# Attention and feed-forward layer on eight cores: projection weights through an fp32 staging ring, paired first transposes, and a separate buffer for the last residual

**Profiler page.** The page is one execution under the profiler, slowest core; times in us unless marked ns, Lnnn a source line. Parts: engine busy times, 40 slices in busy tenths (PEclk is TensorE's granted clock), DMA queues, the critical chain, the costliest instruction groups (busy, mean ns, idle before and its releaser), DMA issues.

```text
span 1531.0 us, 27042 instructions; the slowest of 8 cores (1524.6 to 1531.0 us)
## 1 busy us (share of the span) xinstructions
PE 1498.4 (98%) x10136; PEld 733.4 (48%) x10136; DVE 658.5 (43%) x1241; ACT 459.1 (30%) x600; POOL 258.4 (17%) x572
## 2 busy tenths in 40 slices
PE   4999999999999999999999999999999999999998
PEld 3545555555555544444444444444444444444444
DVE  5164454654634355244345344435524434533113
ACT  3365555555556711011111111111101111111111
POOL 2022232333323531010010010011000001000001
PEclk9999999999999999999999999999999999999999
DMA  7835777868865878223333223424323323412002
GB/s 222 163 95 110 139 143 144 181 149 184 135 129 110 281 248 253 80 90 96 91 117 97 69 95 92 111 83 110 91 76 90 97 91 116 93 50 99 0 1 97
DMA packets 130560, 180.55 MB, mean 118 GB/s; under 512 B 65536, under 2 KB 97280, under 8 KB 129024
## 3 DMA queue, kind: packets, MB, share of 16 engines
q1 hardware_dynamic: 112208, 103.83, 27.5%
q0 software_dynamic: 17936, 74.98, 19.1%
q10 hardware_dynamic: 288, 0.01, 0.0%
HBM read 136.85 MB, written 69.21 MB: 135 GB/s over the span
## 4 chain that ended last, share of the span: by engine, by line
PE 97%; DVE 1%; ACT 1%; DMA 1%; issue 1%; POOL 0%; DVEq 0%; SPq 0%; ACTq 0%; POOLq 0%
PE ps L748 22%; PE ps L733 22%; PE ps L804 21%; PE ps L307 14%; PE ps L353 8%; PE ps L406 5%; PE ps L464 3%; PE ps L327 1%; PE ps L460 1%; PE ps L467 1%; PE ps L691 1%; DMA xst<-x_in 1%; ACT xT L279 0%; PE ps L275 0%; ACT wk_sb L234 0%
## 5 line engine op out<-in xcount | busy, mean ns | idle before, releaser
L733 PE MATMUL ps<-x2T,wg_sb 128*128 128x512 bf16 x1536 | 362.7, 379 | 0.0
L748 PE MATMUL ps<-x2T,wu_sb 128*128 128x512 bf16 x1536 | 362.5, 379 | 0.0
L804 PE MATMUL ps<-wd_sb,hsw 128*128 128x512 bf16 x1488 | 322.5, 379 | 0.0
L740 ACT ACTIVATE sgb<-ps 128x512 bf16<-128x512 f32 x192 | 114.6, 598 | 509.8 <-PE ps L733 496.5
L754 DVE TENSOR_TENSOR hsw<-ps,sgb 128x512 bf16<-128x512 f32 x192 | 132.6, 691 | 306.6 <-PE ps L748 306.2
L748 PEld LDWEIGHTS ps<-x2T,wu_sb 128*128 128x128 bf16 x1536 | 150.2, 98 | 181.5 <-issue 0.8
L733 PEld LDWEIGHTS ps<-x2T,wg_sb 128*128 128x128 bf16 x1536 | 150.1, 98 | 180.9 <-issue 0.2
L804 PEld LDWEIGHTS ps<-wd_sb,hsw 128*128 128x128 bf16 x1488 | 145.6, 98 | 175.5
L175 POOL TENSOR_TENSOR small<-small 128x1 f32<-128x1 f32 x127 | 74.0, 583 | 771.5 <-DVE small L173 771.5
L420 ACT ACTIVATE pb<-ps 128x1024 bf16<-128x1024 f32 (+2 forms) x128 | 117.5, 957 | 124.9 <-PE ps L406 124.9
L411 ACT ACTIVATE pb<-ps 128x1024 bf16<-128x1024 f32 x128 | 124.1, 1022 | 55.4 <-PE ps L406 55.4
(11 more groups left out here) (83 smaller groups left out, 1091.1 us busy)
## 6 DMA issues: line engine op xcount, KB each, us to landing
xx<-x_in SPq DMA_DIRECT2D x34, 512.0 KB, 5.7
attn<-attn_d SPq DMA_DIRECT2D x32, 512.0 KB, 4.3
x_d<-xx POOLq DMA_DIRECT2D x32, 512.0 KB, 6.8
x1r<-x_d SPq DMA_DIRECT2D x32, 512.0 KB, 3.3
out<-x1r POOLq DMA_DIRECT2D x31, 512.0 KB, 3.0
xst<-x_in SPq DMA_DIRECT2D x29, 512.0 KB, 5.6
attn_d<-ast SPq DMA_DIRECT2D x58, 256.0 KB, 4.4
wgb_d<-wgT POOLq DMA_DIRECT2D x24, 256.0 KB, 5.4
```

Of the source, the lines that this page charges most:

```text
L733: mm = te.matmul(gp[:, p2], wg_sb[:, hc * 1024 + dc * 128:hc * 1024 + (dc + 1) * 128], xTn[:, dc * 512:(dc + 1) * 512], start=(dc == 0), s ...
L740: tok["sg", g] = AC.sig(ac.activation(sgb[:, p2], gp[:, p2], AF.Silu, scale=DQ))
L748: mm = te.matmul(upp[:, p2], wu_sb[:, hc * 1024 + dc * 128:hc * 1024 + (dc + 1) * 128], xTn[:, dc * 512:(dc + 1) * 512], start=(dc == 0), ...
L804: mm = te.matmul(ys[:, half * 512:(half + 1) * 512], hsw[:, hc * 512 + tt * 128:hc * 512 + (tt + 1) * 128], wd_sb[:, hc * DM + half * 512: ...
```

**Old kernel.**

| quantity | value |
|---|---|
| time before, median of 3 runs | 1533.03 us (1532.2 to 1534.08) |
| time of the profiled execution | 1532.12 us |
| its span on the slowest core | 1531.0 us |
| spans of the 8 cores | 1524.6 to 1531.0 us |
| TensorE (PE) busy | 1498.4 us, 98% |
| VectorE (DVE) busy | 658.5 us, 43% |
| ScalarE (ACT) busy | 459.1 us, 30% |
| GpSimd (POOL) busy | 258.4 us, 17% |
| mean granted TensorE clock, all cores | 0.997 to 0.999 |
| share of PE in the chain that ended last | 97% |

**Task.**

```python
q, k, v = (heads(ln(x) @ W.T + b) for W, b in ((Wq, bq), (Wk, bk), (Wv, bv)))
# query blocks 0 and last attend to all keys; every other block attends to
# its neighbours, the first block and the last block
x = x + ln(attention(q, k, v))
h = silu(ln(x) @ w_gate.T / 127) * (ln(x) @ w_up.T / 127)
x = x + ln(h @ w_down.T / 127)
```

**Patch.** All three projection weights are now loaded as fp32 by the SyncE queue, in pieces of 512 KB, into six places: the four slots of `wst` and the two halves of `xx`. The key eighths 0 to 4 are cast by ScalarE, 5 to 7 by VectorE, the eight value pieces by VectorE, the query eighths by ScalarE (0 to 3 behind the last `k_group`, 4 to 7 in the first four slots of the attention loop). The GpSimd DMAs that cast are gone. In the start-up order, the transposes of tiles 2 and 3, and of 4 and 5, are issued side by side, those of 2 and 3 ahead of `k_half(0, 1)`; the casts of the key eighths on ScalarE stand earlier or later than they did, and `k_half(0, 3)`, `(1, 3)` and `(2, 3)` come before the transposes of tiles 6 and 7. The loads of x tiles 8 to 10 are issued together behind the first weights. The residual of the last row tile is read into `xx[:, 0:DM]`.

```diff
--- before.py
+++ after.py
@@ -181,8 +181,6 @@
 
     d_x = [Dma(nc, "d_x%d" % i) for i in range(6)]
     d_xt = [Dma(nc, "d_xt%d" % i) for i in range(4)]
-    d_wq = [Dma(nc, "d_wq%d" % i) for i in range(4)]
-    d_wv = [Dma(nc, "d_wv%d" % i) for i in range(2)]
     d_small, d_pc = Dma(nc, "d_small"), Dma(nc, "d_pc")
     d_bv = Dma(nc, "d_bv")
     d_as = [Dma(nc, "d_as%d" % i) for i in range(3)]
@@ -198,20 +196,41 @@
         tok["x", t] = d_x[t if t < 6 else t % 3].sig(sy.dma_start(
             x_at(t), x_in[t * 128:(t + 1) * 128, :]))
 
-    d_ws = [Dma(nc, "d_ws%d" % i) for i in range(4)]
-
-    def wst_at(u):
-        return wst[:, u % 4 * 1024:(u % 4 + 1) * 1024]
-
-    def wst_load(u):
-        SY.need(tok.get(("wk", u - 4)))
-        tok["wst", u] = d_ws[u % 4].sig(sy.dma_start(wst_at(u), wk_d[u]))
+
+
+    w_stage = [wst[:, i * 1024:(i + 1) * 1024] for i in range(4)] + [xx[:, 0:DM], xx[:, DM:]]
+    d_ws = [Dma(nc, "d_ws%d" % i) for i in range(6)]
+    w_free = [None] * 4 + [("xn", 3), ("xn", 4)]
+    w_at = {}
+
+    def w_load(name, u, src, place):
+        SY.need(tok[w_free[place]] if w_free[place] else None)
+        w_at[name, u], w_free[place] = place, (name, u)
+        tok["st", name, u] = d_ws[place].sig(sy.dma_start(w_stage[place], src))
+
+    def wk_load(u):
+        w_load("wk", u, wk_d[u], u % 4)
+
+    def wv_load(i):
+        w_load("wvp", i, wv_d[i // 4][:, i % 4 * 1024:(i % 4 + 1) * 1024], i % 4)
+
+    def wq_load(u):
+        w_load("wq", u, wq_d[u], u - 2 if u >= 6 else u % 4)
+
+    def w_cast(name, u, w_sb, E):
+
+        out, src = w_sb[:, u * 1024:(u + 1) * 1024], w_stage[w_at[name, u]]
+        E.need(tok["st", name, u])
+        if E is AC:
+            tok[name, u] = AC.sig(ac.activation(out, src, AF.Identity))
+        else:
+            tok[name, u] = DV.sig(dv.tensor_copy(out, src))
 
 
     for u in range(3):
         x_load(2 * u)
         x_load(2 * u + 1)
-        wst_load(u)
+        wk_load(u)
     tok["mhalf"] = DV.sig(dv.memset(mhalf, -0.5))
     PO.need(PO.sig(po.memset(ident[:], 1.0)))
     tok["id"] = PO.sig(po.affine_select(ident[:], ident[:], [[-1, 128]], ALU.is_equal, 0.0,
@@ -222,26 +241,6 @@
         po.memset(zeros[:, :, 1280:BW], 0.0)
     tok["ones"] = PO.sig(po.memset(v_sb[:, 64:11 * VW:65], 1.0))
 
-    def w_load(name, d_w, w_sb, w_d, i):
-        tok[name, 2 * i] = tok[name, 2 * i + 1] = d_w[i].sig(po.dma_start(
-            w_sb[:, i * 2048:(i + 1) * 2048].rearrange("p (u e) -> p u e", u=2),
-            w_d[2 * i:2 * i + 2].rearrange("u p e -> p u e")))
-
-    def wk_cast(u):
-        out = wk_sb[:, u * 1024:(u + 1) * 1024]
-        if u < 3:
-            AC.need(tok["wst", u])
-            tok["wk", u] = AC.sig(ac.activation(out, wst_at(u), AF.Identity))
-        else:
-            DV.need(tok["wst", u])
-            tok["wk", u] = DV.sig(dv.tensor_copy(out, wst_at(u)))
-
-    def wq_load(i):
-        w_load("wq", d_wq, wq_sb, wq_d, i)
-
-    def wv_load(n):
-        tok["wv", n] = d_wv[n].sig(po.dma_start(wv_sb[:, n * 4096:(n + 1) * 4096], wv_d[n]))
-
     d_small.sig(ac.dma_start(bqs, bq_d))
     t_small = d_small.sig(ac.dma_start(bk, bk_d))
     AC.need(tok["mhalf"])
@@ -255,7 +254,7 @@
     def ln1_b(t):
         DV.need(tok["r0", t], tok.get(("xTr", t - 2)))
         tok["xn", t] = normalise(3 + t % 2, xn[:, (t % 2) * DM:(t % 2 + 1) * DM], x_at(t))
-        if 6 <= t < NT - 3:
+        if 8 <= t < NT - 3:
             x_load(t + 3)
 
     def xT_tile(t):
@@ -554,48 +553,56 @@
     ln_two(0)
     x_load(6)
     x_load(7)
-    wk_cast(0)
+    wk_load(3)
+    w_cast("wk", 0, wk_sb, AC)
     xT_pe(0)
     xT_pe(1)
+    w_cast("wk", 1, wk_sb, AC)
     k_half(0, 0)
-    wst_load(3)
-    wst_load(4)
+    wk_load(4)
+    wk_load(5)
     ln_two(1)
     xT_pe(2)
-    wk_cast(1)
-    wst_load(5)
+    xT_pe(3)
     k_half(0, 1)
-    xT_pe(3)
+    w_cast("wk", 2, wk_sb, AC)
+    wk_load(6)
     for u in (0, 1):
         k_half(1, u)
     ln_two(2)
-    xT_pe(4)
-    wk_cast(2)
-    wst_load(6)
     for p in (0, 1):
         k_half(p, 2)
+    w_cast("wk", 3, wk_sb, AC)
+    wk_load(7)
+    xT_pe(4)
     xT_pe(5)
-    for u in range(3):
+    w_cast("wk", 4, wk_sb, AC)
+    for p in (0, 1):
+        k_half(p, 3)
+    for u in range(4):
         k_half(2, u)
     ln_two(3)
-    for u in range(3, 5):
-        wk_cast(u)
-    wst_load(7)
+
+    wv_load(0)
+    for u in range(5, NU):
+        w_cast("wk", u, wk_sb, DV)
+        wv_load(u - 4)
     tok["bv"] = d_bv.sig(sy.dma_start(bv_rep[:], bv_d.to_broadcast([128, DM])))
-    x_load(8)
-    for u in range(5, NU):
-        wk_cast(u)
-
-    PO.need(tok["wst", 6])
-    for n in range(2):
-        wv_load(n)
-    for i in range(4):
-        wq_load(i)
+    for i in range(8):
+        w_cast("wvp", i, wv_sb, DV)
+        if i < 4:
+            wv_load(i + 4)
+        else:
+            wq_load(i - 4)
+        if i % 4 == 3:
+            tok["wv", i // 4] = tok["wvp", i]
+    for t in (8, 9, 10):
+        x_load(t)
+    for u in (6, 7):
+        wq_load(u)
     DV.need(t_small)
     tok["bqs"] = DV.sig(dv.tensor_scalar(bqs, bqs, QSCALE, None, ALU.mult))
     xT_pe(6)
-    for p in range(3):
-        k_half(p, 3)
     xT_pe(7)
     for p in range(3):
         k_half(p, 4)
@@ -604,6 +611,10 @@
     for u in range(5, NU):
         for c in (0, 1):
             k_group(c, u)
+    for u in range(4):
+        w_cast("wq", u, wq_sb, AC)
+        if u < 2:
+            wq_load(u + 4)
     for n in range(2):
         for j in range(4):
             v_group(0, j, n)
@@ -632,6 +643,8 @@
         if not few:
             scores(c, u, 2, 0)
             scores(c, u, 3, 1)
+        if n < 4:
+            w_cast("wq", n + 4, wq_sb, AC)
         if more:
             v_group(c + 1, *v_order[u])
         if c + 2 < NCH:
@@ -660,6 +673,12 @@
         SY.need(tok.get(("out", i - 1)), tok["x1st", i])
         return d_xr.sig(sy.dma_start(x1r[:], x1_d[t * 128:(t + 1) * 128, :]))
 
+    def y_load_last(i):
+
+        t = tiles[i]
+        SY.need(tok["x1st", i], tok["x1st", i - 1], tok["xfree", i - 1], tok["xfree", i])
+        return d_xx[0].sig(sy.dma_start(xx[:, 0:DM], x1_d[t * 128:(t + 1) * 128, :]))
+
     def y_bias():
 
         return DV.sig(dv.scalar_tensor_tensor(sc_(2, 3), mv_(2)[:, 0:1], -1.0, sc_(2, 1),
@@ -682,7 +701,7 @@
 
         t = tiles[i]
         ys = yp[:, (i % 2) * 1024:(i % 2 + 1) * 1024]
-        t_x1 = y_load(i)
+        t_x1, xr = y_load_last(i), xx[:, 0:DM]
         mv = mv_(2)
         parts = [(ys[:, 0:512], 0), (ys[:, 512:768], 512), (gp[:, 0:256], 768)]
         for out, lo in parts:
@@ -710,16 +729,16 @@
         for out, lo in parts:
             cols = slice(lo, lo + out.shape[1])
             if lo < 768:
-                t_o = DV.sig(dv.scalar_tensor_tensor(x1r[:, cols], out, sc_(2, 1), x1r[:, cols],
+                t_o = DV.sig(dv.scalar_tensor_tensor(xr[:, cols], out, sc_(2, 1), xr[:, cols],
                                                      ALU.mult, ALU.add))
             else:
                 DV.need(t_n)
-                t_o = DV.sig(dv.tensor_add(x1r[:, cols], x1r[:, cols], out))
+                t_o = DV.sig(dv.tensor_add(xr[:, cols], xr[:, cols], out))
             if lo != 512:
                 start = 512 if lo else 0
                 SY.need(t_o)
                 tok["out", i] = d_end.sig(sy.dma_start(
-                    out_d[t * 128:(t + 1) * 128, start:cols.stop], x1r[:, start:cols.stop]))
+                    out_d[t * 128:(t + 1) * 128, start:cols.stop], xr[:, start:cols.stop]))
 
     def gate(g):
         n, hc = g // NHC, g % NHC
```

**After the run.** About level: a run takes 0.32% less time than it did.

The change makes the kernel faster: the ratio of its time to the time before is 0.9968, 95% interval 0.9957 to 0.9979, which is 4.9 us of 1533.1 us (3.2 to 6.6 us). Its executions spread somewhat more than those of before: 1524.1 to 1533.6 us with a median of 1529.0 us, against 1530.7 to 1538.2 us with a median of 1533.0 us. (Executions in which the cores of a whole die ran much longer at a lower clock are left out of all comparisons.) The profiled execution took 1524.09 us, near the lower end, so the 8.0 us between the two profiled spans (1531.0 and 1523.0 us) overstate the gain.

What follows compares the result with a forecast made beforehand. The prediction took the start-up to be bound by TensorE waiting for ScalarE; 4.4 + 1.3 + 1.4 - 2.1 = 5.0 us gained gave 1528.0 us, 8 times in 10 between 1525.2 and 1531.0 us.

Steps and rivals of the forecast that it cites:

- A microsecond won in the start-up should reach the end.: Whole kernel: the start-up sets later TensorE work going, so time saved there should shorten the kernel equally.
- TensorE is busy almost without a gap from about 80 us on: After the start-up: TensorE has almost no idle time from about 80 us; the start-up sets when that work begins.
- the query casts in the attention loop, put at nothing: Attention loop: the query casts fall into ScalarE's idle time; no cost was put in the sum.
- Waits for the key casts, put at 4.4 us.: Start-up: casting key eighths 1 and 2 before they are needed removes TensorE's whole 4.4 us wait.
- Waits for transpose copies, put at 1.3 us.: Start-up: paired transposes hide one of three waits for ScalarE's copies, gaining 1.3 us.
- The clock, put at 1.4 us.: Start-up: without the gap, 16 half-size products run at 113 ns instead of 199 ns each, gaining 1.4 us.
- Added ScalarE work, put at 2.1 us.: Start-up: casts 3 and 4 move to ScalarE where TensorE needs PSUM banks emptied, costing 2.1 us.
- Loads late enough to stop TensorE, the way to 1536 us.: Before the value groups: one four-slot queue delivers value or query weights 8 us late; clock falls, time 1536 us.
- The buffer for the last residual, put at nothing.: Tail: the wait before the last residual is 0.06 us, so its own buffer gives about nothing.

**Why the prediction was right, and where its steps were off.**

The main cause of the measured gain is the order of work on ScalarE and TensorE in the start-up. With that order alone the kernel was 0.9961 of before (6.0 us) and its median core took 1522.7 us, the same as with the whole change (0.9968, 4.9 us). With the new loads and the new last buffer alone it was 0.9995 of before.

- **The whole.** I forecast 5.0 us; 4.9 us were measured (3.2 to 6.6). The forecast of the start-up's order as the cause was right; that the sum meets the time so closely is partly luck, because two errors of about equal size cancel: the start-up gave more than I summed, and not all of it reached the slowest core.
- **"A microsecond won in the start-up should reach the end."** With the order alone, in one round with the kernel before, the median core went from 1529.0 to 1522.7 us, 6.3 us, but the slowest core of eight, which sets the time, only from 1533.5 to 1529.2 us, 4.3 us. What takes the rest back is shown in single executions: near 300 us some cores wait for a transposing DMA into `xT`, one of them 5.4 us with a clock of 0.52 behind it. With the feed-forward transposes issued two slots later, the changed kernel's median core gained 5.6 us on the kernel before and its slowest core 7.0 us (1525.4 us, ratio 0.9945), which fits; but that was another round on another chip, without the unshifted kernel beside it. I argued from one core's chain and asked nothing about the spread over cores. The premise that TensorE is busy almost without a gap from about 80 us on holds: between 80 and 1510 us it was busy for 1426.6 of 1430 us before and 1428.0 us after, so the query casts in the attention loop, put at nothing, cost nothing that shows.
- **Waits for the key casts, put at 4.4 us.** They fell to 0.8 us, so 3.6 us. Moving these two casts and nothing else made the kernel 0.9975 of before, 3.8 us, so they are the largest piece that was measured alone.
- **Waits for transpose copies, put at 1.3 us.** The prediction let the pairs hide one wait of three; they hid two. The waits fell from 3.8 to 1.3 us, so 2.5 us: this term was too small by half. With the casts alone moved they rose to between 4.5 and 5.2 us, so this part comes with the rest of the new order. That it is the pairing itself was not tested alone.
- **The clock, put at 1.4 us.** The mechanism was right and the size too small, because the term covered only the 16 products behind one gap, while on the same core the 16 before them had taken 3.38 us and the eight before those 1.86 us, at the low pace too. Two of eight cores before had reached the higher rate when the third group of products began, at 24.4 us, and kept it; they needed 45.2 us from first transpose to first value group. The others reached it later or lost it again and needed 46.3 to 48.6 us. With the order of before and only the idle time filled by transposes of the identity, all eight needed 44.1 to 45.5 us and the median core gained 3.0 us, though the time of the kernel did not follow (0.9994). In the changed kernel no window of the start-up shows a low clock, but its first products still ran at the low pace (40 in 6.65 us on the slowest core), so it does not win all of it.
- **Added ScalarE work, put at 2.1 us.** New waits of 2.1 us in total for PSUM banks appeared. The agreement to 0.1 us is partly luck: 1.5 us of it comes where the term had it, with the cast of eighth 4 (30.41 us, 1.07 us) right in front of the emptying that TensorE waits for, but the other 0.6 us, at 39 us, stands behind the copies of the transposes of tiles 6 and 7 and no cast. Terms as measured on the two slowest cores, with the five half groups from `k_half(0, 1)` on (40 half-size products: 1.86, 3.38 and 3.19 us before, 6.65 us after) for the clock: 3.6 + 2.5 + 1.8 - 2.1 = 5.8 us, against 48.6 - 42.2 = 6.4 us between the slowest cores of the two profiles.
- **Loads late enough to stop TensorE, the way to 1536 us.** This did not come about. The last value piece was cast at 52.8 us, while the second half of the value groups starts at about 61.9 us (55.03 us and half of 13.81 us), a margin of 9 us. The Trainium skill, "DMA: Bandwidth & Descriptors", section "Issuing engines are not separate DMA queues", says that DMAs of all engines share the same 16 DMA engines and that spreading them only saves issue time. The run with the load path alone fits this: moving the weights from the GpSimd queue to SyncE's gave 0.9995. The old load path was not harmless in every order, though: with only the two key casts moved early and the GpSimd loads kept, the load of key eighth 7 took 20.7 us to land on one core and TensorE waited 2.4 us.
- **The buffer for the last residual, put at nothing.** The wait in front of it was 0.06 us before and after.

Not settled: why the transposing DMA lands late on some cores and not on others. In the profiled executions with the order alone, with two casts moved and with the idle time filled, eight of 24 cores had such a wait (0.3 to 5.7 us), with the load path alone two of eight (0.3 and 1.3 us). All four come from one round on one chip. The profiled executions of the kernel before and of the changed kernel, from another round, had none. So it is not shown that the change brings these waits, or that the round or chip does not. The changed kernel's slower executions (up to 1533.6 us, with cores at a clock of 0.996 to 0.997) are put down to such waits only because the tail was absent in six executions with the later transposes (1525.4 to 1527.3 us, where 11 of the changed kernel's 17 were slower than that). Why the same shift gained nothing in the kernel before (0.9996) stays open too; what was seen is that its slowest core in the profiled execution had been at a clock of 0.50 in the start-up, a loss that the shift does not touch.

**What to carry to other kernels.**

Where an engine runs in program order, look at what stands in front of the instruction that the bottleneck waits for: two casts called a little earlier were worth 3.8 us here, while moving 8 MB of weight loads to another queue, alone, was worth nothing. A gap on TensorE can cost more than its length: behind one of 2.2 us, 16 products took 3.19 us on one core and 1.91 us on another. Since this differs from core to core, read the granted clock and the durations of every core and not only of the slowest one. The time is that of the slowest of eight cores: compare the median core with the slowest, and if a gain shows in the first and not in the second, look for a later wait that only some cores meet.

**What the runs showed of the hardware.**

- The granted clock of the first windows reads 1.00 although TensorE runs at half pace: before, the first eight half-size products, at 16.21 us, took 1.87 us, and eight of them at full pace took 0.90 us (5.41 us for 48). The pace has to be read from durations until the first change is recorded. On one core before, 16 products took 3.57 us, with 1.00 in every window. In windows that lie wholly at one rate the column then shows 0.50 or 1.00. The Trainium skill, "TensorE: Matmul & The Clock Gate", section "What's actually happening", has two rates only, 1.2 and 2.4 GHz; the 0.50 of 22 to 34 us on one core of the kernel before with the later feed-forward transposes agrees.
- Transposes of the identity kept the clock up. With 68 of them in the gaps (16 in 1.21 to 1.91 us, 28 in 1.73 us) no core of eight showed a low clock in the start-up; without them five of eight did, at some point between 18 and 38 us, and a sixth ran at the low pace without a mark in the column. All groups of 16 products behind them took 1.91 us, against up to 3.57 us without.
- A transposing DMA into `xT` took between 4.2 and 18.7 us to land, among those issued from 250 to 310 us. The wait that it caused was up to 5.7 us, and the window behind the one of 5.4 us had a clock of 0.52.
- A load of 512 KB into `wst` can take 6 or 20 us. With two key casts moved early it was issued 0.7 to 1.7 us behind the first of two value loads of 1 MB on the GpSimd queue on five cores, and took 19.7 to 20.7 us to land; in the kernel before it was issued at most 0.4 us behind that load, and took at most 7.0 us on all eight cores. One more core, 0.15 us behind, took 19.1 us, so the order of issue is not shown to be all of the reason.
